# Edge stages of a four-layer graph network: order of the turns, the bank waits, and layer 0's loads and vector steps

**Profiler page.** The page is one execution under the profiler, slowest core; times in us unless marked ns, Lnnn a source line. Parts: engine busy times, 40 slices in busy tenths (PEclk is TensorE's granted clock), DMA queues, the critical chain, the costliest instruction groups (busy, mean ns, idle before and its releaser), DMA issues.

```text
span 6390.2 us, 104434 instructions
## 1 busy us (share of the span) xinstructions
PE 4682.8 (73%) x25280; PEld 3581.3 (56%) x25280; DVE 4290.7 (67%) x12296; ACT 2683.8 (42%) x6452; POOL 4424.7 (69%) x6661
## 2 busy tenths in 40 slices
PE   7788557777777775007998877688887769999776
PEld 3577445555555554004555577555557745555676
DVE  8888557777777775555666599644437855555688
ACT  0355323333333332443333367533336743333577
POOL 1477467777767774886666588777767867777588
PEclk9999878888888877558999988899988989999888
DMA  9544511111111112982222278522228832222587
GB/s 419 190 110 110 70 34 38 36 34 36 36 37 34 35 36 76 281 272 62 58 59 56 65 245 266 157 64 64 62 73 259 270 109 56 58 55 56 175 268 227
DMA packets 636449, 742.45 MB, mean 116 GB/s; under 512 B 245749, under 2 KB 479443, under 8 KB 629704
## 3 DMA queue, kind: packets, MB, share of 16 engines
q1 hardware_dynamic: 537160, 576.31, 29.9%
q0 software_dynamic: 99200, 165.16, 9.8%
HBM read 447.67 MB, written 311.60 MB: 119 GB/s over the span
## 4 chain that ended last, share of the span: by engine, by line
PE 38%; POOL 22%; issue 15%; DMA 8%; ACT 7%; DVE 5%; SPq 4%; POOLq 1%; DVEq 0%; ACTq 0%
PE ps_f L920 13%; POOL sb_RS L1735 5%; PE ps_o L997 4%; PE ps_o L991 4%; PE ps_o L980 3%; PE ps_o L976 3%; SPq L440 3%; POOL sb_XG L794 2%; PE ps_o L985 2%; DMA sb_GN<-agg_dst 2%; DMA sb_XD<-x_in,sb_A 2%; POOL sb_RST L838 2%; POOL sb_RS L1733 2%; POOL sb_XD L798 2%; ACT sb_M L1172 2%
## 5 line engine op out<-in xcount | busy, mean ns | idle before, releaser
L1688 ACT ACTIVATE sb_XI<-sb_XI,sb_NM,sb_RS 128x160 f32<-128x160 f32 x1600 | 701.6, 509 | 351.9 <-POOL sb_NM L1737 350.8
L1172 ACT COPY sb_M<-ps_o 128x192 f32<-128x192 f32 (+2 forms) x800 | 245.6, 307 | 910.5 <-PE ps_o L997 904.4
L991 PEld LDWEIGHTS ps_o<-sb_MSG,sb_SEL 128*128 128x128 f32 x1600 | 322.0, 224 | 502.4 <-issue 502.4
L991 PE MATMUL ps_o<-sb_MSG,sb_SEL 128*128 128x192 f32 (+2 forms) x1600 | 457.6, 373 | 169.5 <-issue 152.9
L1310 DVE TENSOR_TENSOR sb_P<-ps_f,sb_S 128x512 f32<-128x512 f32 x200 | 138.0, 690 | 560.4 <-PE ps_f L920 560.4
L885 POOL DMA_INDIRECT agg_dst<-sb_M,sb_IDX x400 | 406.7, 1017 | 151.7 <-issue 132.1
L794 POOL DMA_INDIRECT sb_XG<-x_a,sb_A x400 | 408.3, 1021 | 131.0 <-issue 122.3
L916 PE MATMUL ps_f<-sb_con,sb_XG 128*128 128x128 f32 (+1 forms) x1200 | 158.8, 276 | 462.2 <-DVE sb_XG L1288 462.2
L1735 POOL TENSOR_TENSOR sb_RS<-sb_RS,sb_con 128x4 f32<-128x4 f32 x400 | 423.9, 1060 | 33.3
L1639 PE MATMUL ps_f<-sb_con,sb_XI 128*128 128x128 f32 x1200 | 213.3, 306 | 318.2 <-DMA sb_GN<-agg_dst 184.3
L997 PE MATMUL ps_o<-sb_M,sb_CAR 128*128 128x192 f32 (+2 forms) x1500 | 431.2, 373 | 17.5 <-ACT sb_M L1172 0.2
(11 more groups left out here) (256 smaller groups left out, 14425.8 us busy)
## 6 DMA issues: line engine op xcount, KB each, us to landing
x_a<-sb_XI SPq DMA_DIRECT2D x200, 328.0 KB, 2.4
sb_XI<-x_a SPq DMA_DIRECT2D x200, 328.0 KB, 3.3
sb_GN<-agg_dst SPq DMA_DIRECT2D x200, 320.0 KB, 3.9
agg_dst<-sb_zeros SPq DMA_DIRECT2D x25, 1536.0 KB
agg_src<-sb_zeros SPq DMA_DIRECT2D x25, 1536.0 KB
sb_GN<-agg_dst SPq DMA_DIRECT2D x100, 384.0 KB, 3.8
sb_GN<-agg_src SPq DMA_DIRECT2D x100, 384.0 KB, 3.9
sb_XI<-x_in SPq DMA_DIRECT2D x100, 328.0 KB, 3.6
```

Of the source, the lines that this page charges most:

```text
L991: pe.matmul(to, SEL[:, u, q, :], MSG[:, u, q, 0:MW[L]], start=True, stop=False, skip_group_check=True)
L1172: act.copy(M[:, u, q, 0:MW[L]], O[:, q, MAT[L]:MAT[L] + MW[L]]).then_inc(sems["a_sum"], 1)
L1688: ins = act.activation(XI[:, v, q, 0:C], XI[:, v, q, 0:C], ACT.Identity, scale=RS[:, b, q:q + 1], bias=NM[:, b, q:q + 1])
```

**Old kernel.**

- runs (us): 6402.03, 6414.39, 6416.5; median 6414.39
- profiled execution (us): 6392.14, span 6390.2
- TensorE clock granted, mean: 0.867
- PE busy: 4682.8 us (73%)
- DVE busy: 4290.7 us (67%)
- ACT busy: 2683.8 us (42%)
- POOL busy: 4424.7 us (69%)

**Task.**

```python
# layer 3, per edge (layers 1 and 2 are alike, 1 with silu)
rhat = edge_attr / jnp.linalg.norm(edge_attr, axis=-1, keepdims=True)
sh1 = SQRT3 * rhat
w = jax.nn.relu(edge_feature @ W_fc1) @ W_fc2      # 64 attributes per edge
xs = (s @ W_nl0)[dst]                              # gathered node rows
xv = jnp.einsum('nmi,mk->nki', v, W_nl1)[dst]
out0a = w0 * xs
out0b = w3 * (jnp.einsum('emi,ei->em', xv, sh1) * INV_SQRT3)
out1a = (w1 * xs)[:, :, None] * sh1[:, None, :]
out1b = w2[:, :, None] * xv
out1c = w4[:, :, None] * (jnp.cross(xv, sh1[:, None, :]) * INV_SQRT2)
agg = jax.ops.segment_sum(tp, src, num_segments=N) / DENOM
# layer 0: features of both ends normalised, two such products in a row,
agg = jax.ops.segment_sum(alpha * h, dst, num_segments=n)   # alpha: softmax per node
# each layer
x = _layernorm(x + layer(x, ...), axis=-1)
```

**Change tried.**

- Layers 0 to 3, `outputs`: the product into bank q waits only for ScalarE's copy of bank q of the group before, where it waited for all four.
- Layers 1 and 2: the turn of the edge attributes (`p_at`, copied as `a_at`) stands ahead of the turns of scalars and vectors, on TensorE and ScalarE, where it stood behind them.
- Layer 3: the 64 attributes are also loaded into `XG[:, u, :, 0:S]`, beside the gathered scalars, so one turn and one copy serve both. `fc3` reads rows 0 to 63 of `XTs`, `hs3` rows 64 to 127. The turn and the copy of the attributes alone are gone.
- SyncE: the load of `A` waits for `p_xtv` (was `p_at`); in layer 0 the load of a later group's `A` is issued ahead of the load of this group's links, where each link load, which waits for `d_mb` of an earlier group, stood ahead of the next `A`.
- Layer 0, GpSimd: the gather of tile 0 stands behind `cross(i, u, 2)`, with those of tiles 1 and 2.
- Layer 0, VectorE: `dots` stands behind the first step of `logits`, for the next group (was at the end of the body, for the group after next), and `means` ahead of `normalise`.

```diff
--- before.py
+++ after.py
@@ -73,7 +73,7 @@
...
         at += cols
-    for L, (hs, at_rows, hid, sw) in enumerate(((128, 32, 0, 160), (128, 64, 64, 96), (128, 10, 100, 64), (64, 64, 64, 96))):
+    for L, (hs, at_rows, hid, sw) in enumerate(((128, 32, 0, 160), (128, 64, 64, 96), (128, 10, 100, 64), (128, 64, 64, 96))):
         put(f"hs{L}", hs, P)
@@ -299,8 +299,9 @@
...
 
-        events(ALL, "p_xts", "p_xtv", "p_at", "p_hs", "p_hv", "p_wab", "p_w3", "p_out", "p_sum",
-               "a_xts", "a_xtv", "a_at", "a_s2", "a_v", "a_sum", "d_p1", "d_p3", "d_car", "d_er",
+        events((0, 1, 2), "p_at", "a_at")
+        events(ALL, "p_xts", "p_xtv", "p_hs", "p_hv", "p_wab", "p_w3", "p_out", "p_sum",
+               "a_xts", "a_xtv", "a_s2", "a_v", "a_sum", "d_p1", "d_p3", "d_car", "d_er",
                "d_tb1", "d_v1", "l_dot", "d_dt")
@@ -347,7 +348,7 @@
...
         ATC = (0, A64, A10, A64)
-        HSK = (128, 128, 128, 64)
+        HSK = (128, 128, 128, 128)
 
@@ -762,12 +763,20 @@
...
                     else:
-                        on(sp, "p_at", L, i - 1, u)
+                        on(sp, "p_xtv", L, i - 1, u)
                 sp.dma_start(A[:, u, :, :], rows[i * 2 + u]).then_inc(row_ready[u], 16)
-                if L == 0:
-
-                    two_before(sp, "d_mb", L, i, u)
-                    sp.dma_start(MK[V3:V3 + H, u, 0:GRP], links[bass.ds(i * 2 + u, 1), :].broadcast_to([H, GRP])).then_inc(link_ready[u], 16)
+                if L == 3:
+                    sp.dma_start(XG[:, u, :, 0:S], rows[i * 2 + u][:, :, A64:A64 + S]).then_inc(row_ready[u], 16)
+
+            def load_link(i, u):
+
+                two_before(sp, "d_mb", L, i, u)
+                sp.dma_start(MK[V3:V3 + H, u, 0:GRP], links[bass.ds(i * 2 + u, 1), :].broadcast_to([H, GRP])).then_inc(link_ready[u], 16)
+
+            def attention_loads(i, u, more, more2):
+                if more2:
+                    load(i + 1, u)
+                load_link(i, u)
             if L:
@@ -775,8 +784,12 @@
...
                     else:
-                        on(sp, "p_at", L - 1, HALF - 1, v)
-            loop(sp, HALF, load)
+                        on(sp, "p_xtv", L - 1, HALF - 1, v)
+                loop(sp, HALF, load)
+            else:
+                for u in range(2):
+                    load(0, u)
+                loop_edges(sp, attention_loads)
 
@@ -787,7 +800,8 @@
...
                 if tiles[0] == 0:
-                    pool.wait_ge(row_ready[u], i * 16 + 16 * (HALF * L + 1))
+                    loads = 16 if L < 3 else 32
+                    pool.wait_ge(row_ready[u], i * loads + 16 * HALF * L + loads)
                 pool.sem_inc(gate, 1)
@@ -859,11 +873,9 @@
...
                         scatter(i + (u - 1), 1 - u)
-                    if more3:
-                        gather(i + 1 + u, 1 - u, range(0, 1))
                     cross(i, u, 2)
                     if more3:
-                        gather(i + 1 + u, 1 - u, range(1, 3))
+                        gather(i + 1 + u, 1 - u, range(0, 3))
                     if more2:
@@ -925,21 +937,23 @@
...
                     on(pe, "l_se", L, i, u)
+                if L < 3:
+                    before(pe, "d_p1", L, i, u)
+                    flip(F[2], k_at, lambda q: A[:, u, q, ATC[L]:ATC[L] + k_at], "p_at")
                 before(pe, "d_p3", L, i, u)
-                flip(F[0], HSK[L], (lambda q: xs[:, q, 0:P]) if L < 3 else (lambda q: xs[:, q, S:2 * S]), "p_xts")
+                flip(F[0], P, lambda q: xs[:, q, 0:P], "p_xts")
                 before(pe, "d_p5" if L != 2 else "a_v", L, i, u)
                 flip(F[1], P, lambda q: xs[:, q, 2 * S:2 * S + P], "p_xtv")
-                before(pe, "d_p1", L, i, u)
-                flip(F[2], k_at, lambda q: A[:, u, q, ATC[L]:ATC[L] + k_at], "p_at")
 
...
                 if L:
-                    on(pe, "a_at", L, i, u)
+                    on(pe, "a_at" if L < 3 else "a_xts", L, i, u)
                     before(pe, "a_hid", L, i, u)
                     pe.sem_inc(gate, 1)
-                    product(F[3], "p_hid", W(f"fc{L}"), AT[0:k_at, u, :])
+                    product(F[3], "p_hid", W(f"fc{L}"), (AT if L < 3 else XTs)[0:k_at, u, :])
                 on(pe, "a_xts", L, i, u)
-                product(F[0], "p_hs", W(f"hs{L}"), XTs[0:HSK[L], u, :])
+                k_hs = 0 if L < 3 else S
+                product(F[0], "p_hs", W(f"hs{L}", r0=k_hs), XTs[k_hs:P, u, :])
 
@@ -968,11 +982,12 @@
...
 
-                before(pe, "a_sum", L, i, u, per=Q)
                 on(pe, "d_p1", L, i, u)
...
                     e = slice(q * P, (q + 1) * P)
+
+                    wait(pe, sems["a_sum"], i * (2 * Q) + (base("a_sum", L) * Q + u * Q + q + 1 - Q))
                     pe.matmul(O[:, q, 0:sw + V], P1[:, u, e], W(f"oab{L}"), start=True, stop=False, skip_group_check=True)
@@ -1142,9 +1157,10 @@
...
             def turned(i, u):
-                move(XTs[0:HSK[L], u, :], F[0][0:HSK[L], :], "a_xts", "p_xts", i, u)
+                if L < 3:
+                    move(AT[0:ATR[L], u, :], F[2][0:ATR[L], :], "a_at", "p_at", i, u)
+                move(XTs[:, u, :], F[0][:, :], "a_xts", "p_xts", i, u)
                 move(XTv[:, u, :], F[1][:, :], "a_xtv", "p_xtv", i, u)
-                move(AT[0:ATR[L], u, :], F[2][0:ATR[L], :], "a_at", "p_at", i, u)
 
@@ -1417,6 +1433,8 @@
...
                 dve.tensor_tensor(LA[:, :, :], LA[:, :, :], O[:, :, V:V + S], ALU.max).then_inc(sems["d_la"], 1)
+
+            def gated_logits(i, u):
                 vectors(VV[:, :, :], i, u, 1, 0, 192, False, True)
@@ -1492,6 +1510,9 @@
...
                 logits(i, u)
+                if more:
+                    dots(j, v)
+                gated_logits(i, u)
                 if more2:
@@ -1508,11 +1529,9 @@
...
                     selectors(j, v)
+                means(i, u)
                 if more2:
                     normalise(i + 1, u)
-                means(i, u)
-                if more2:
-                    dots(i + 1, u)
 
@@ -1524,7 +1543,6 @@
...
                 normalise(i, u)
-                dots(i, u)
 
@@ -1532,6 +1550,7 @@
...
                 prepare_attention(0, 0)
+                dots(0, 0)
             silu(0, 0)
@@ -1903,8 +1922,8 @@
...
         if L == 3:
-            put("hs3", 0, 0, ls, c_h)
-            put("hs3", 0, S, ls, c_h)
+            put("hs3", S, 0, ls, c_h)
+            put("hs3", S, S, ls, c_h)
         else:
```

**Predicted.** Each edge stage, a loop of 50 groups, was taken as bound by the slowest ring of waits in one group. Savings 120 + 45 + 0 + 60 = 225 us gave about 6190, taken as 6205 us, range 6130 to 6290.

**Effect.** New time over old: 0.9535, so faster.

The kernel took 6112.51 us (median of 4 runs, 6108.58 to 6113.45) where the kernel before took 6410.02 us beside it (6402.03 to 6416.5): a ratio of 0.9535, 95% interval 0.9519 to 0.9552, 297.5 us less.

The account below looks back on a forecast made before the run.

Parts of the forecast that it names:

- Layer 2: Layer 2 edge stage: GpSimd's queue fills the 12.1 us of a group, so TensorE's gains are idle time: 0 us.
- the group read: Edge stages: one group's length read from the timelines, 34.1 us in layer 0, 14.56 in layers 1 and 3, 12.1 in layer 2.
- Layer 0: Layer 0 edge stage: early loads and cross product first remove VectorE's 2.54 us wait; about 2.4 us a group, 120 us.
- The wait for the last gather: Layer 0: VectorE waits 1.84 us for the last gather before the scan; nothing extra was counted from it.
- Layer 1: Layer 1 edge stage: TensorE's 0.41 us wait goes whole, about half of its 0.99 us remains; 0.9 us a group, 45 us.
- Layer 3's number: Layer 3 edge stage: TensorE's ring falls by 1.6 us, but GpSimd's limits the gain to 1.2 us a group, 60 us.
- The cap: Layer 3: GpSimd's ring of four gathers, four scatters, the power and the dot is near 13.3 us a group.
- The 15 us added at the end: Whole kernel: forecast raised from about 6190 to 6205 us, since such rings seldom close as tightly as drawn.
- the way to slower: Layer 0 dots hold TensorE and GpSimd, adding 1.1 us per group; denser matmuls lower the clock elsewhere: 6450 us; chance slower 0.03.

**Why the direction was right and the time too high.**

**The main cause of the 297.5 us: shorter chains of waits in a group of all four edge stages, and in layers 2 and 3 a TensorE clock that no longer falls.** From the first to the last group, layer 0 saved 94.4 us (up to 111.9, see below), layer 1 49.7, layer 2 65.4, layer 3 61.9. The part that decides layer 2 is the attribute turn with its copy in front. Put into the kernel before without the bank waits, it took layer 2 from 642.9 to 573.1 us; with only ScalarE's copy of the attributes moved back behind the other two in the changed kernel, layer 2 went from 577.5 to 667.3 us, and layer 1 from 667.1 to 747.2 us. In layer 1 the copy in front and the bank waits share the gain: put in one at a time they saved 25.8 and 29.8 us.

**Layer 2 was the step that failed.** The prediction said that GpSimd's queue fills the 12.1 us of a group, so that TensorE's gains are idle time: 0 us. Measured were 65.4 us, of the 92.5 us by which the forecast of 6205 us was too high. The 0 was read from one group at full clock. The stage's mean was 13.12 us a group: in 28 of its 49 groups TensorE's clock fell to 0.50 for about 3 us after TensorE had sat idle 0.93 us for the copy of the attributes (a wait that the groups at full clock had too); such a group took 13.8 to 13.9 us and was bounded by TensorE, with GpSimd waiting. The 1 us between the mean and the group read is 49 us over the stage. With the copy early the stage ran at a clock of 1.00, GpSimd's wait for VectorE fell from 50.2 us in 29 waits to 10.7 us in one, and these 49 us came back. The other 16 us (0.33 us a group) go with less time on GpSimd at full clock: its product of the gathered scalars took 0.63 us there instead of 1.06. That this is their cause is argued, not isolated. The fault could have been seen ahead: the stage's length against 49 times the group read would have shown 1 us a group missing.

The clock was not set by itself in any run; it moved with the wait. In layer 2 it was 0.93 with the wait as before, 0.90 with the wait kept and the bank waits eased, 0.92 with the wait put back into the changed kernel, and 1.00 in all three kernels where the copy came first. That the wait leads to the fall in layer 2 is shown by these runs. The wait alone is not enough, though: in layer 1 of the kernel before it was as long (0.99 us in the group read), and the clock stayed at 1.00; with the copy put back last in the changed kernel it was up to 1.4 us there, and the clock was 0.95. Why only part of the groups fell is open.

**Layer 0 was right in its mechanism and sized too high.** Expected were 2.4 us a group, 120 us, from VectorE's wait of 2.54 us for the cross product. It was 94.4 us, or 1.93 us a group; measured from an execution of a kernel with the same layer 0 as before, which took 1639.4 us there, 111.9 us or 2.28 us a group. Over the stage the wait was 85.3 us in 38 waits, 1.74 us a group, and it did go. The group read was 34.1 us long, the mean 33.1. VectorE's waits, us in all, times, longest, in the kernel before:

```profile
DVE sb_C L1345 <- POOL sb_C L805: 85.3, 38, 3.1
DVE sb_XN L1384 <- POOL sb_RST L838: 81.9, 47, 2.8
DVE sb_STAT L1354 <- DMA sb_XD<-x_in,sb_A: 63.4, 47, 2.3
```

and after:

```profile
DVE sb_STAT L1370 <- DMA sb_XD<-x_in,sb_A: 88.5, 47, 3.3
...
DVE sb_XN L1400 <- POOL sb_RST L852: 30.7, 36, 1.3
```

The wait for the last gather grew from 63.4 to 88.5 us, so 25 us of the gain turned into a longer wait, which the prediction had taken as constant. What it also left out is the wait for GpSimd's power (`RST`): with only the early loads and the cross product ahead of the gathers it was 115.4 us, and that kernel's layer 0 took 1572.6 us. `means`, put ahead of `normalise`, works in that time: 30.7 us are left, and 97.0 us with `means` put back. With it put back layer 0 took 1543.2 us instead of 1527.5; that these 15.7 us come from it is likely but not shown, as two executions of one and the same layer 0 differed by 17.5 us.

**Layer 1 was right.** The prediction took the whole of TensorE's 0.41 us wait for the last sum's copy and half of its 0.99 us wait for the attributes: 45 us. Measured were 49.7; its parts alone gave 29.8 us (bank waits) and 25.8 us (turn in front).

**Layer 3's number was right in part by luck.** The prediction had TensorE's group fall by 1.6 us, and GpSimd's work, near 13.3 us a group, cap the gain at 1.2 us a group: 60 us expected, 61.9 measured. The cap is there: the joint turn alone saved 60.7 us, the bank waits alone 26.9, both 61.9. But it lies at 13.64 us, not 13.3, and the stage did not start from the 14.56 us of the group read: its mean was 14.90, as in 9 of its 49 groups the clock fell to 0.50 and the group took 16.2 us instead of 14.6. These nine were some 15 us, which the prediction did not know of and which the change gave back (the clock went from 0.98 to 1.00). Without them the saving would have been about 47 us, an estimate from these lengths.

**The 15 us added at the end, and the way to slower.** The prediction added 15 us since such chains of waits seldom close as drawn; layer 1's closed as drawn, and the addition widened the miss. Its way to slower was that `dots`, moved behind the logits, would hold TensorE's turn and GpSimd's order, 1.1 us a group in layer 0, and that denser products would lower the clock elsewhere: 6450 us. The first half was in part real: TensorE waited 161.0 us over layer 0 for `dots` ahead of its turn, where it had waited 114.9 us for `means` before; yet the stage got shorter. The second half went the other way: over the profiled executions the clock rose from 0.867 to 0.876.

**What to carry to other kernels.**

Read a loop's mean length from the stage before you take one group for it; where the two differ by more than a few per cent, look for a second kind of group, and for TensorE read the granted clock in windows finer than a group. An idle stretch on TensorE can cost more than its length: in layer 2, two kernels that differ there only in the order of three ScalarE copies are apart by 90 us, while TensorE's wait for the copy itself sums to 67 us in the slower one. Shortening one wait can also lengthen a stage that has another: here the bank waits, eased alone, made layer 2 19.6 us longer, so the wait for the first product had to be eased first.

**What the runs showed that was not expected.**

- Easing the bank wait alone made layer 2 longer, 642.9 to 662.5 us, at a clock of 0.90 instead of 0.93. Why is open. With the copy in front it was 577.5 us with the bank wait eased and 573.1 us without. There the bank wait brings nothing or costs 4 us.
- GpSimd's product of the gathered scalars with the edge's attribute in layer 2 took 1.06 us in the kernel before and 0.63 us after, the same operation at another phase to VectorE. The timeline of the kernel before shows VectorE's comparison of two tiles in on-chip memory slowed beside it:

```profile
4242.99 1.33 DVE L1306 TENSOR_TENSOR sb_CAR<-sb_con,sb_CARRY 128x512 f32<-128x512 f32 x1
```

  In a group of layer 2 after the change this comparison took 0.72 us. The 0.43 us saved on GpSimd is of the size of the 0.33 us by which a group at full clock got shorter. The Trainium skill, "SBUF — State Buffer", Who interferes with whom, says that a VectorE instruction with two SBUF inputs contends with a GpSimd instruction that reads SBUF. The trace agrees with that: 1.33 and 1.06 us side by side, 0.72 and 0.63 us apart; which input pair clashed was not isolated.
- Cut from 256 to 16 elements per partition, that product still took 0.67 us in the kernel before and 0.24 us (median) after, so its size sets only about 0.4 us of it.
